# Attention's reciprocal and q, k scales from ScalarE's logarithm and exponential, with a Newton step, in a fused layer kernel on one core

**Trace summary.** How to read it: one execution, slowest core, us unless ns; L and a number is a source line. 1 busy time by engine, 2 the same in 40 slices (tenths; PEclk the granted TensorE clock), 3 DMA queues, 4 the chain that set the end, 5 groups by cost and what they waited for, 6 DMA issues and landing times. The chain is left out here.

```text
span 1618.7 us, 53235 instructions
## 1 busy us (share of the span) xinstructions
PE 1502.7 (93%) x20960; PEld 1325.7 (82%) x20960; DVE 1556.8 (96%) x5996; ACT 1088.4 (67%) x2964; POOL 417.2 (26%) x359
## 2 busy tenths in 40 slices
PE   2999999999999999999999999999999998989997
PEld 1788888988888888888788888788887887878887
DVE  5999999999999999999999999999999999999994
ACT  5567867766876678676758766686777755555641
POOL 3011223323222421243213324212422142211001
PEclk8999999999999999999999999999999999999999
DMA  5111101111101111011110111101111001111011
GB/s 182 28 28 28 28 4 27 29 28 28 28 2 28 28 35 28 2 35 28 34 28 4 33 28 34 28 5 32 28 34 34 22 15 34 34 35 34 12 29 37
DMA packets 26154, 48.51 MB, mean 30 GB/s; under 512 B 4528, under 2 KB 5680, under 8 KB 25776
## 3 DMA queue, kind: packets, MB, share of 16 engines
q1 hardware_dynamic: 25904, 45.11, 10.7%
HBM read 7.34 MB, written 4.19 MB: 7 GB/s over the span
## 5 line engine op out<-in xcount | busy, mean ns | idle before, releaser
L522 PE MATMUL acc<-upw,sg 128*128 128x128 f32 x4096 | 484.6, 277 | 0.0
L522 PEld LDWEIGHTS acc<-upw,sg 128*128 128x128 f32 x4096 | 470.0, 192 | 2.6
L604 ACT ACTIVATE sg<-stream 128x512 f32<-128x512 f32 x512 | 305.9, 598 | 171.5 <-PE stream L489 147.0
L487 PE MATMUL stream<-xs,down 128*128 128x128 f16 x2048 | 353.6, 220 | 36.7 <-ACT flipped L751 15.5
L488 PE MATMUL stream<-xs,down 128*128 128x128 f16 x2048 | 353.2, 220 | 0.0
L489 PE MATMUL stream<-xs,down 128*128 128x128 f16 x2048 | 353.1, 220 | 0.0
L1138 DVE TENSOR_TENSOR sg<-sg,gate 128x1024 f32<-128x1024 f32 x256 | 304.8, 1206 | 26.1 <-PE gate L511 26.1
L511 PEld LDWEIGHTS gate<-vbd,hot_b 128*128 128x128 f16 x8192 | 258.8, 99 | 63.0 <-DMA vbd<-vw 43.9
L511 PE MATMUL gate<-vbd,hot_b 128*128 128x64 f16 x8192 | 270.0, 194 | 37.0 <-DMA vbd<-vw 27.1
L1128 DVE TENSOR_TENSOR hot_b<-iota_b,b 128x4096 f16<-128x4096 f16 x128 | 301.2, 2373 | 0.0
L487 PEld LDWEIGHTS stream<-xs,down 128*128 128x128 f16 x2048 | 201.7, 98 | 56.8 <-ACT flipped L751 22.3
(11 more groups left out here) (141 smaller groups left out, 2626.6 us busy)
## 6 DMA issues: line engine op xcount, KB each, us to landing
vbd<-vw SPq DMA_DIRECT2D x128, 192.0 KB, 3.6
vbd<-vw SPq DMA_DIRECT2D x128, 64.0 KB, 2.0
out<-x_all SPq DMA_DIRECT2D x16, 256.0 KB, 2.1
x_all<-x SPq DMA_DIRECT2D x1, 3584.0 KB, 12.6
sg<-down_t SPq DMA_DIRECT2D x1, 1024.0 KB, 6.7
x_all<-x SPq DMA_DIRECT2D x1, 512.0 KB, 3.5
sg<-w_gu_t SPq DMA_DIRECT2D x1, 256.0 KB, 4.3
w_qkv<-w_qkv_t SPq DMA_DIRECT2D x1, 192.0 KB, 3.8
```

The source lines that it names most:

```text
L487: pe.matmul(o, down[:, 0, e], xs[:, odd, 0, tok], start=True, stop=False)
L522: pe.matmul(acc[:, t, :], sg[:, t % 2, a, :], upw[:, a, :], start=(a == 0), stop=False)
L604: act.activation(sg[:, t % 2, 4 * j:4 * j + 4, :].rearrange("p a t -> p (a t)"), bank(f"down {t}", m, j), ACT.Silu).then_inc(dn_out, 1)
```

**Old kernel.**

- median of three runs: 1621.17 us (1618.44 to 1621.31)
- time of the profiled execution: 1620.48 us, span 1618.7 us
- granted TensorE clock, mean: 0.989 of full speed
- busy: ScalarE (ACT) / GpSimd (POOL): 1088.4 / 417.2 us
- one-hot comparison, mean of 128: 2373 ns
- GpSimd f32 multiply of 512 elements in `divisors`, mean of 16: 1277 ns
- GpSimd's power of 8 elements (`qk_scales`), mean of 16: 1638 ns
- ScalarE's wait for TensorE before it takes out an expert product, all: 147.0 us

**Reference program.**

```python
def attn(x, w_qkv, w_swiglu, w_out):          # x: 8 x 1024 x 128, already layer-normed
    q, k, v = split(einsum('btd,ed->bte', rms_norm(x), w_qkv), 3)
    q, k = rms_norm(q), rms_norm(k)           # v * rsqrt(mean(v * v) + 1.19e-7)
    w = exp(k)
    kv = cumsum(w * v, axis=1)
    w = cumsum(w, axis=1)
    y = sigmoid(q) * kv / (w + 1e-06)
    u, g = split(einsum('bte,fe->btf', y, w_swiglu), 2)
    return x + einsum('btd,ed->bte', u * silu(g), w_out)

def ffn(h, ...):                              # h: the layer-normed rows
    # product keys: per head (4) the best 8 of 128 first keys and of 128 second keys,
    # the best 8 of their 64 sums; an expert is (first index, second index), 2048 experts in use
    scores, pos = top_k(sx[..., :, None] + sy[..., None, :], 8)
    ew = silu(h . down_embed[indices]) * softmax(scores)
    mlp = (silu(h @ w_gate.T) * (h @ w_up.T)) @ w_down.T
    return mlp + sum(ew * up_embed[indices])

x = x + 0.5 * ffn(layernorm(x))
x = x + attn(layernorm(x))
x = x + 0.5 * ffn(layernorm(x))
```

**Patch.**

`invert`, the reciprocal on VectorE, goes. ScalarE makes a seed `exp(-ln(s))` of the divisor s over the block's 512 columns (`share_seeds`, `share_seeds_out`), GpSimd multiplies the divisor and the numerator by the seed (`refine`), and VectorE ends with one combined operation `(s*y0 - 2) * (-v*y0)`, the Newton step, in place of the plain product. The q, k scales, a power -0.5 on GpSimd, become `exp(-0.5 * ln(msq))` on ScalarE, and four small GpSimd operations as the Newton step. Mixing has six stages in place of five, and a block's stages start at other slots: `6 * (m // 4) + m % 4 + 1`, four blocks in consecutive slots and then two slots without a start. On GpSimd the prefix sums, the divisors and the scales stand behind other waits. The weighting of the one-hot `hot_a` writes both parts of the weight in one instruction for the first tile and one for the other three, two in place of four, over the same elements; `w_2` has another layout for it.

```diff
-        w_2 = sb("w_2", [P, 2, TPB * GR, 2], F16)
+        w_2 = sb("w_2", [P, TPB * GR, 2, 2], F16)
...
-            begin = m + m // 2 + 1
-            divide = begin + 5 if m % 2 and m < NB - 1 else begin + 4
-            mix_slots += [[begin, begin + 1, begin + 2, divide, divide + 1]]
+            begin = 6 * (m // 4) + m % 4 + 1
+            mix_slots += [[begin, begin + 1, begin + 2, begin + 4, begin + 5, begin + 6]]
...
-                wait(act, share_d, 3 * (m - 4) + 2)
+                wait(act, near_d, 2 * (m - 4) + 2)
                 act.wait_ge(qkv_mm, 3 * m + 2)
                 act.activation(flat(q_exp[:, buf]), bank("qkv", m, 1), ACT.Copy, scale=-1.0).then_inc(qkv_out, 1)
                 act.wait_ge(qkv_mm, 3 * m + 3)
-                act.copy(flat(wkv[:, buf, 1]), bank("qkv", m, 2)).then_inc(qkv_out, 1)
+                act.activation(flat(wkv[:, buf, 1]), bank("qkv", m, 2), ACT.Copy, scale=-1.0).then_inc(qkv_out, 1)
...
-                wait(act, rqk_d, m)
                 act.activation(msq[:], ssq[:], ACT.Copy, scale=1.0 / P, bias=RMS_EPS).then_inc(ss_d, 1)
+                wait(act, rqk_d, 4 * m)
+                act.activation(half_msq[:], ssq[:], ACT.Copy, scale=0.5 / P, bias=0.5 * RMS_EPS).then_inc(ss_d, 1)
+
+            def scale_seeds(m):
+                act.wait_ge(ss_d, 2 * m + 1)
+                wait(act, rqk_d, 4 * m)
+                act.activation(rqk_seed[:], msq[:], ACT.Ln).then_inc(seed_d, 1)
+
+            def scale_seeds_out(m):
+                act.wait_ge(seed_d, 2 * m + 1)
+                act.activation(rqk_seed[:], rqk_seed[:], ACT.Exp, scale=-0.5).then_inc(seed_d, 1)
+
+            def share_seeds(m):
+                act.wait_ge(share_d, 3 * m + 2)
+                act.activation(flat(q_exp[:, m % 4]), flat(wkv[:, m % 4, 0]), ACT.Ln).then_inc(inv_d, 1)
+
+            def share_seeds_out(m):
+                seed = flat(q_exp[:, m % 4])
+                act.wait_ge(inv_d, 2 * m + 1)
+                act.activation(seed, seed, ACT.Exp, scale=-1.0).then_inc(inv_d, 1)
 
             def exponentials(m):
                 buf = m % 4
-                act.wait_ge(rqk_d, m + 1)
+                act.wait_ge(rqk_d, 4 * m + 4)
...
+                    for m in mixed(n, 1):
+                        scale_seeds(m)
+                    for m in mixed(n, 3):
+                        share_seeds(m)
+                    for m in mixed(n, 1):
+                        scale_seeds_out(m)
+                    for m in mixed(n, 3):
+                        share_seeds_out(m)
...
-                pool.wait_ge(ss_d, m + 1)
+                pool.wait_ge(ss_d, 2 * m + 2)
+                pool.wait_ge(seed_d, 2 * m + 2)
                 wait(pool, ek_d, 4 * m)
                 wait(pool, eq_d, 5 * m)
-                pool.tensor_tensor(rqk[:], msq[:], mhalf[:], ALU.pow).then_inc(rqk_d, 1)
+                pool.tensor_tensor(rqk[:], rqk_seed[:], half_msq[:], ALU.mult).then_inc(rqk_d, 1)
+                pool.wait_ge(rqk_d, 4 * m + 1)
+                pool.tensor_tensor(rqk[:], rqk[:], rqk_seed[:], ALU.mult).then_inc(rqk_d, 1)
+                pool.wait_ge(rqk_d, 4 * m + 2)
+                pool.tensor_tensor(rqk[:], c15[:], rqk[:], ALU.subtract).then_inc(rqk_d, 1)
+                pool.wait_ge(rqk_d, 4 * m + 3)
+                pool.tensor_tensor(rqk[:], rqk_seed[:], rqk[:], ALU.mult).then_inc(rqk_d, 1)
...
+            def refine(m):
+
+                buf = m % 4
+                pool.wait_ge(inv_d, 2 * m + 2)
+                pool.tensor_tensor(wkv[:, buf, 0], wkv[:, buf, 0], q_exp[:, buf], ALU.mult).then_inc(near_d, 1)
+                pool.wait_ge(share_d, 3 * m + 3)
+                pool.tensor_tensor(wkv[:, buf, 1], wkv[:, buf, 1], q_exp[:, buf], ALU.mult).then_inc(near_d, 1)
+
...
+                for m in mixed(n, 4):
+                    refine(m)
+                if cur:
+                    pool.wait_ge(hot_d, 4 * n + 3)
+                if second and n > -2:
+                    deviation(n + 2)
                 for m in mixed(n, 2):
                     weigh_values(m)
                     prefixes(m)
-                for m in mixed(n, 3):
-                    if m % 2 == 0:
+                if not mixed(n, 2):
+                    for m in mixed(n, 3):
                         divisors(m)
-                if cur:
-                    pool.wait_ge(hot_d, 4 * n + 3)
-                if second and n > -2:
-                    deviation(n + 2)
-                for m in mixed(n, 3):
-                    if m % 2:
-                        divisors(m)
-                for m in mixed(n, 1):
-                    qk_scales(m)
                 if cur:
                     pool.wait_ge(hot_d, 4 * n + 4)
                 for m in mixed(n, 0):
                     mix_scales(m)
+                if mixed(n, 2):
+                    for m in mixed(n, 3):
+                        divisors(m)
                 if second and n > -2:
                     if nxt:
                         pool.wait_ge(tail_d, at(n + 1, "shifted"))
                     low_part(n + 2, odd)
+                for m in mixed(n, 1):
+                    qk_scales(m)
...
-                dve.tensor_tensor(w_2[:, 1], w_t[:, :, None].broadcast_to(twice), w_2[:, 0],
+                dve.tensor_tensor(w_2[:, :, 1], w_t[:, :, None].broadcast_to(twice), w_2[:, :, 0],
                                   ALU.subtract).then_inc(tail_d, 1)
 
             def weigh_hot(n):
 
-                def weighted(t0, t1, part):
+                def weighted(t0, t1):
                     rows = slice(t0 * GR, t1 * GR)
+                    shape = [P, (t1 - t0) * GR, 2, NA // 2, 2]
                     return dve.tensor_tensor(
-                        by_pair(vw[:].rearrange("p t g c a -> p (t g) c a")[:, rows, part]),
-                        by_pair(hot_a.rearrange("p t g a -> p (t g) a")[:, rows]),
-                        w_2[:, part, rows, None, :].broadcast_to([P, (t1 - t0) * GR, NA // 2, 2]), ALU.mult)
-
-                dve.wait_ge(tail_d, at(n, "hot_a"))
-                weighted(0, 1, 0)
+                        vw[:].rearrange("p t g c (h l) -> p (t g) c h l", l=2)[:, rows],
+                        by_pair(hot_a.rearrange("p t g a -> p (t g) a")[:, rows])[:, :, None].broadcast_to(shape),
+                        w_2[:, rows, :, None, :].broadcast_to(shape), ALU.mult)
+
                 dve.wait_ge(tail_d, at(n, "w_lo"))
-                weighted(0, 1, 1).then_inc(v0_d, 1)
-                weighted(1, TPB, 0)
-                weighted(1, TPB, 1).then_inc(v_d, 1)
+                weighted(0, 1).then_inc(v0_d, 1)
+                weighted(1, TPB).then_inc(v_d, 1)
...
-            def invert(m):
-                share = wkv[:, m % 4, 0]
-                dve.wait_ge(share_d, 3 * m + 2)
-                dve.reciprocal(share, share).then_inc(y_d, 1)
-
             def mean_values(m):
                 share = wkv[:, m % 4, 0]
-                dve.wait_ge(y_d, 2 * m + 1)
-                dve.wait_ge(share_d, 3 * m + 3)
-                dve.tensor_tensor(share, share, wkv[:, m % 4, 1], ALU.mult).then_inc(y_d, 1)
+                dve.wait_ge(near_d, 2 * m + 2)
+                dve.scalar_tensor_tensor(share, share, 2.0, wkv[:, m % 4, 1], ALU.subtract, ALU.mult).then_inc(y_d, 1)
...
+                for m in mixed(n, 5):
+                    mix_residual(m)
+                if nxt:
+                    pick_second(n + 1)
+                if cur:
+                    weigh(n, 3, 1)
                 for m in mixed(n, 4):
-                    mix_residual(m)
-                if nxt:
-                    pick_second(n + 1)
-                if cur:
-                    weigh(n, 3, 1)
-                for m in mixed(n, 3):
-                    invert(m)
+                    mean_values(m)
...
-                for m in mixed(n, 3):
-                    mean_values(m)
```

More of the change, by code:

```diff
@@ L126, in emit @@
         msq = sb("msq", [P, 2 * TPB])
+        half_msq = sb("half_msq", [P, 2 * TPB])
+        rqk_seed = sb("rqk_seed", [P, 2 * TPB])
+        c15 = sb("c15", [P, 2 * TPB])
         rqk = sb("rqk", [P, 2 * TPB])
@@ L202, in emit @@
         share_d = sem("share_d")
+        seed_d = sem("seed_d")
+        inv_d = sem("inv_d")
+        near_d = sem("near_d")
         y_d = sem("y_d")
@@ L278, in stream_uses @@
                 cur, nxt, second = n >= 0, 0 <= n + 1 < SLOTS, n + 2 < SLOTS
-                uses += [("yt", m, 0) for m in mixed(n, 4)]
+                uses += [("yt", m, 0) for m in mixed(n, 5)]
                 if nxt:
@@ L283, in stream_uses @@
                     uses += [("down 1", n, j) for j in range(4)]
-                uses += [(kind, m, 0) for m in mixed(n, 4) for kind in ("g", "u")]
+                uses += [(kind, m, 0) for m in mixed(n, 5) for kind in ("g", "u")]
                 if nxt:
@@ L292, in stream_uses @@
                     uses += [("turn", n + 2, 0)]
-                uses += [("o", m, 0) for m in mixed(n, 4)]
```

(33 more changed lines are left out.)

**Predicted.** VectorE was taken to set the pace in most slots, TensorE close behind and taking over after the change. Sum: 1621 - 8 (slots) - 4 (weighting) - 3 (GpSimd) + 3 (ScalarE), with a little for sliding work, gives 1606 us, range 1585 to 1630.

**After the run.** The edit cost 5.4% of the run time.

The changed kernel takes 1707.84 us, median of four runs (1707.39 to 1708.81), against 1620.63 us before in the same comparison: 1.0539 of before, 95% interval 1.0524 to 1.0554, or 87 us slower.

What follows compares the result with a forecast made beforehand.

Steps and rivals of the forecast that it cites:

- step 6: Gains: 8 us from the slots with TensorE limiting, 4 us from the merged weighting, some 3 us on GpSimd's divisor piece.
- Step 1: Whole kernel: VectorE sets the pace in most slots, TensorE close behind, 1556.8 and 1502.7 us busy of 1618.7 us.
- Step 2: VectorE: 16 reciprocals of 3343 ns, 53.5 us, go; the merged weighting saves an estimated 4 us of 79.7 us.
- Step 3: ScalarE: logarithm and exponential share a table, so the sum holds no charge for extra table loads.
- the strongest way to lose: ScalarE: logarithm/exponential switches load tables, 1283 ns each, up to three more in over 20 slots; about 1645 us.
- Step 4: ScalarE before the key products: two 512-column passes and the scales' wait for four small GpSimd steps, charged 3 us.
- Step 5: ScalarE's chain ahead of the key products: no price per microsecond of delay; only 3 us charged for passes and wait.
- TensorE takes over as the limit: Slots: little of VectorE's 53.5 us can be cashed; 1556 us before, 1548 after, 8 us gained, towards 20 with sliding.
- TensorE's full slots: Slots with both ends of mixing cost TensorE 51.4 us each; six in the old plan, twelve in the new.
- TensorE's share of mixing: TensorE: a block's mixing is about 32 times a 277 ns product, 8.9 us, half in first stage, half in last.

**Why the prediction was wrong.**

The prediction was 1606 us, faster with 0.70, in a range to 1630 us; the kernel took 1707.84 us.

**The main cause.** ScalarE runs a fixed list in every slot, and between the softmax weights' exponential and its copy of the next key products the change put table loads and a wait for GpSimd. TensorE and VectorE need what stands behind, and both stopped. With the logarithms replaced by copies, so that 50 loads of 1283 ns went and nothing else, the kernel took 1663 us: 44 us less. With, beside that, the seeds of the q, k scales made a slot earlier, so that ScalarE no longer waited for GpSimd's four Newton steps, it took 1621.8 us: 42 us less again. Together that is 86 us of the 87 us.

How the 86 us divide depends on the order of the steps. With the q, k scales back on GpSimd's power and the reciprocal's loads kept (32 of the 50), the kernel took 1654.2 us, 54 us under the changed kernel; without those 32 loads it took 1622.6 us. So the route of the scales, loads and round trip, is 54 us, and the loads of the reciprocal's route are 32 us.

Two terms of the sum therefore failed: the loads, put at nothing by a shared table, and the 3 us charged for the passes and the wait. The gains of 8, 4 and 3 us in the same sum did not come either (step 6).

**Step 1, TensorE and VectorE set the pace: wrong once ScalarE's chain grew.** It was taken from busy shares of 93% and 96%, with ScalarE at 67%. In the changed kernel ScalarE is at 69%, and VectorE waits 88.4 us for its key products (2.8 us before) and 35.1 us for its doubled indices, which ScalarE copies (1.4 us before). The share said nothing of the one stretch where ScalarE's work ends last.

**Step 2, 53.5 us come off VectorE, and 4 us of weighting: right in size.** VectorE is 51.6 us less busy, and the weighting is 4.2 us shorter. It gave nothing, since VectorE waits in that time: its three waits grew by 138.2 us together, and 138.2 - 51.6 is the 87 us.

**Step 3, one shared table for logarithm and exponential: wrong, and worth 44 us.** The change's order is exponential, logarithm, exponential, and the trace has a load of 1283 ns before each: two more in 25 slots, 64 us of ScalarE. The Trainium skill (ScalarE: Activation LUTs, Table sets: the hidden batching unit) says that logarithm followed by exponential takes one load, since one set has both. The trace does not agree with that for this program: the exponential behind the logarithm has a load of its own (L741 and L750, 25 times). The measurement decides. Why the shared set was not used here, no run shows. The prediction did name the loads as the strongest way to lose, with 1645 us; that is 39 us over its sum, near the 44 us that they cost. What it left out is the next two steps.

**Step 4, 3 us for the passes and for the wait on GpSimd: far too small.** The wait alone is 23.1 us in 16 waits; the round trip, two 8-element passes and that wait, gave back 42 us when it was taken off the chain. That its place and not its work is what costs is shown by the run that kept all passes and steps and made the seeds a slot earlier. It took 1621.8 us, as much as one with GpSimd's power in their place, 1622.6 us.

**Step 5, what a microsecond on this chain costs: the sum has no term for it.** It can be set against the stretch from the weights' exponential to the next key products' copy, added up over the 31 slots of each timeline. That stretch grew from 133 us before to 240 us in the changed kernel. Taking the 50 loads out shortened it by 57 us, and the kernel by 44 us; taking the scales' round trip out shortened it by another 29 us, and the kernel by 42 us. Thirty-two loads put alone into the old kernel, with 32 one-element activations, made it 46 us longer and the kernel 49 us. So its price runs from 0.8 to 1.4 us for a microsecond, by slot and by what else is on it: the divisors' loads, put back into a kernel without any, made two slots with exponentials 4.1 and 5.0 us longer and two without 0.0 and 1.2 us, for 2.57 us of loads in each.

The clock is probably part of that price. When TensorE had stood idle for 5.5 us, its granted clock was 0.50, 1.2 GHz, and the products that caught up ran at that level for 2.9 us. The same 20,960 matmuls took 1502.7 us before and 1523.7 us in the changed kernel, at a mean clock of 0.989 and 0.958. They still took 1524.5 us with the loads gone, so the 44 us of the loads are not TensorE's busy time; they took 1508.7 us with the round trip off the chain as well, 16 us less, where the kernel gained 42 us. How much of the 42 us the clock gave back was not shown by a run of its own.

**Step 6, gains of 8 us from the slots, 4 us from the weighting and 3 us on GpSimd: their 15 us did not come.** With loads and wait gone, everything else of the change together is level with the kernel before (1621.8 us against 1619.9 us, a ratio of 1.0005 with an interval of 0.9992 to 1.0017). VectorE has 42.6 us less to do there and waits 43.5 us more, 19 us of it for TensorE's gate products and 24 us for ScalarE. That TensorE takes over as the limit, as forecast, is thus less than half of it. The slot plan was taken at no cost of its own beyond TensorE's full slots; alone in the old kernel, with nine such slots for six, it cost 18 us (1640 us against 1622 us), with VectorE waiting 24.9 us more for ScalarE. TensorE's share of mixing was taken as 142 us from 277 ns a product; the groups of those products are 113.9 us busy in the profile before, so a full slot was put somewhat too long. GpSimd's last divisor step still took 2300 ns in the mean (2554 ns before), the step before it rose from 1277 to 1491 ns, and the one-hot comparison took 2362 ns (2373 ns), so the 3 us did not come. How much of the level result belongs to each of these pieces was not measured.

**What to carry to other kernels.**

Before work moves to an engine that is "only 67% busy", look at the stretch of its list that ends last for the others, and count there, per pass, every table load and every round trip to another engine. A short dependent chain (seed, four small steps elsewhere, back) belongs a stage ahead of its use, where its wait is nobody's. A stall that leaves TensorE idle for microseconds can cost more than its length: after 5.5 us without work its products ran at the lower clock for another 2.9 us here.

**What was not expected of the hardware.**

- A load of a table stands before the exponential although a logarithm's load came 2 us earlier: three loads of 1283 ns each between 819.45 and 824.40 us of the changed kernel. Work went on within 0.02 us of a load's end.
- The granted clock was 0.50 from 828 us on, after three products in the 3 us before and then 5.54 us without one, and 0.91 in the window from 834 us. The products from 831.6 to 834.3 us started every 0.107 us, and from 834.6 us on every 0.056 us.
- Two instructions for the weighting in place of four saved 0.13 us a slot (79.7 us and 75.5 us in 32 slots); the mean of one rose from 684 to 1221 ns for twice the elements, so nearly all of the time goes by elements.
